# Sums by a scan over a scan, and a division by a seed from ScalarE and one step of Newton's, in a two-layer WKV and mixture-of-experts kernel

## The chip, the core and the metric

The kernel runs on one core of a Trainium2 chip. The engines named here are TensorE (PE in the rows; PEld is its loading of weights), VectorE (DVE), ScalarE (ACT), GpSimd (POOL) and SyncE (SP), with the DMA queues beside them. Each engine works off its own instructions in their order, and engines wait for each other by semaphores. The metric is the device time of one execution in microseconds.

## The reference

The input x has 4 x 512 tokens of 512 channels; two layers follow each other, each `x = x + ffn(wkv(x, side))`. The WKV part works on keys and values k = v = `side`, with a decay for each channel and batch:

```python
ek, ekv = exp(min(k, 30)), exp(min(k, 30)) * v
# a_t = a_(t-1) * decay + ekv_t, and the same for ek; once forward, once in reverse over the 512 tokens
num = nf + nb - ekv + euk * v          # euk = exp(min(u + k, 30))
den = df + db - ek + euk
base = sigmoid(r) * (num / maximum(den, 1e-8))
out = base * (0.8 + 0.2 * tf)          # tf: one number for each batch
```

The feed-forward part adds a shared expert and the two best of 8 experts (layer 0) or 14 (layer 1) for each token, each `silu(x W1) * (x W3)` and then `W2`, with an inner width of 352.

## The kernel before, in words

A WKV unit is one batch and 128 of the channels: channels on the partitions, 512 tokens along the free axis. There are 32 units, 16 for each layer. A unit's steps on VectorE are the parts 1 to 7 of `wkv_part`: part 1 scans `ek` forward and in reverse (two scans, L746 and L747), part 2 adds both (L751), parts 3 and 4 do the same for `ekv` (L746, L747, L753), part 5 takes the maximum with 1e-8 (L757) and the reciprocal of the first half (L759), part 6 the reciprocal of the second half, and part 7 multiplies it all (L762, into `ratio`). ScalarE makes `ek` and `euk` (L490, L491, `exps`). GpSimd clamps both (L390, L393, `clamp`), makes the products with v (L400, L402, `products`), and adds the unit's own term to the denominator (L412, `add_den`) and to the numerator (L418, `add_num`).

The feed-forward part works in half-units of 128 tokens and one half of the shared expert: 32 turns for each layer, one half-unit each. TensorE transposes g (GT), does the up-projection of the half-unit two turns ahead (`h`), and the down-projection (`Y`); each projection splits its operands in a high and a low part. ScalarE makes the high part of g (`gTh`, L526) and the Silu (`g`, L522), VectorE the gate product (L814) and the low parts (`gTl`, L784; `xTl`, L776). Behind the turns come the slots, each 128 tokens of one chosen expert: 39 in layer 0 and 45 in layer 1. The tokens are gathered ahead by GpSimd's indirect DMAs, and the results, copied from PSUM by ScalarE (L547, the copy of Y), are added to the output by indirect DMAs that follow each other one by one. Slots without tokens stand first, in both kernels.

The WKV units are woven into this by two tables of points, `FOUR` and `SIX` (L239), three points in each turn of layer 0, two in each of layer 1. Units 0 to 3 stand ahead of the turns, with the splits of the first weights (`static_lo`, L789) between them; units 4 to 7 go by `FOUR` (one unit in four points, 1.33 turns), units 8 to 15 by `SIX` (one unit in six points, two turns: the paired turns), units 16 to 24 in layer 0's slots (one unit in four slots, which the text calls the quarters of a unit), units 25 to 31 in layer 1's turns (one unit in three turns). The parts stand in the order of each engine as the code is written; nothing is planned while it runs.

## Time and profile before

| | us |
|---|---|
| median of 3 runs | 1279.03 (1275.66 to 1279.66) |
| profiled execution | 1281.26 |
| its span | 1279.2 |
| TensorE busy | 1053.2 (82%) |
| VectorE busy | 876.8 (69%) |
| GpSimd busy | 565.1 (44%) |
| ScalarE busy | 504.9 (39%) |

The span is the time from the first to the last instruction; 2.06 us of the profiled execution lie around it. Busy shares are means over stages with different limits, so a stage is read by its own window. The granted clock is the share of full speed that TensorE was given. In a timeline the bracket behind a row holds the idle time of the engine ahead of the instruction, and what ended it.

### The profile page before, as it was taken

The page shows a single profiled execution, that of the slowest core. Times are in us where ns is not written, and L with a number is a line of the kernel's source. Part 1 is how long each engine was busy: PE and PEld are TensorE (multiplying, and loading weights), DVE is VectorE, ACT ScalarE, POOL GpSimd, SP SyncE. Part 2 cuts the span into 40 slices and gives each one's busy share as a digit, 9 for nine tenths or more (in the row PEclk, how much of TensorE's full clock was granted, in tenths as well). Part 3 has the DMA queues.
Part 4 walks back from the last instruction along what each step waited for, and adds up shares of the span by engine and source line. Part 5 has one row for each costly group of instructions (what it writes and reads, how often), then busy time and mean ns, then how long its engine had stood idle before and what let it go on. Part 6 is the DMA issues. An engine that isn't in the chain of part 4 may idle for free.

```text
span 1279.2 us, 20772 instructions
## 1 busy us (share of the span) xinstructions
PE 1053.2 (82%) x6015; PEld 968.6 (76%) x6016; DVE 876.8 (69%) x1051; ACT 504.9 (39%) x767; POOL 565.1 (44%) x408
## 2 busy tenths in 40 slices
PE   1067798889985899998984899999795999999991
PEld 0066688889874788896973899999684999999981
DVE  7979999995675878667972687882774564322471
ACT  3113442443225354345543334332225464433571
POOL 7746544552023777775741144430013443444322
PEclk9998788898996899999995999999896999999997
DMA  5401111101138655446567011110138787754686
GB/s 193 155 25 42 35 40 50 50 30 37 42 127 278 153 114 122 84 83 182 131 159 234 26 50 42 46 46 26 36 113 292 189 247 186 175 94 88 150 235 181
DMA packets 49842, 146.73 MB, mean 115 GB/s; under 512 B 7248, under 2 KB 7248, under 8 KB 49744
## 3 DMA queue, kind: packets, MB, share of 16 engines
q1 hardware_dynamic: 28368, 93.19, 20.7%
q0 software_dynamic: 21376, 52.44, 20.6%
q8 instruction: 37, 0.61, 0.2%
...
## 4 chain that ended last, share of the span: by engine, by line
PE 52%; DVE 20%; DMA 9%; issue 8%; ACT 4%; POOL 2%; DVEq 1%; ACTq 1%; SPq 1%; POOLq 0%; PEldq 0%
PE h L1162 10%; PE h L1163 10%; PE h L1164 10%; PE Y L1182 5%; DVE bwd L747 5%; PE Y L1178 4%; PE Y L1179 4%; DMA xacc_raw<-in_wts 4%; DVE fwd L746 3%; DVE rec L759 3%; PE GT L1170 2%; DMA x_d<-xacc_raw,slot_i 2%; PE XT L1153 2%; PE XT L1193 2%; DMA x_d<-yb,slot_i 2%
## 5 line engine op out<-in xcount | busy, mean ns | idle before, releaser
L1162 PE MATMUL h<-w_hi,xTh 128*128 128x352 f32 x1112 | 386.4, 348 | 26.3 <-DVE xTl L776 20.0
L1163 PE MATMUL h<-w_lo,xTh 128*128 128x352 f32 x1112 | 373.3, 336 | 0.0
L1164 PE MATMUL h<-w_hi,xTl 128*128 128x352 f32 x1112 | 372.1, 335 | 0.0
L1162 PEld LDWEIGHTS h<-w_hi,xTh 128*128 128x128 f32 x1112 | 223.0, 201 | 30.8 <-DVE xTl L776 22.2
L1163 PEld LDWEIGHTS h<-w_lo,xTh 128*128 128x128 f32 x1112 | 222.9, 200 | 0.0
L1164 PEld LDWEIGHTS h<-w_hi,xTl 128*128 128x128 f32 x1112 | 221.7, 199 | 0.0
L432 POOL DMA_INDIRECT bTs<-base_d,slot_i x84 | 98.7, 1175 | 199.3 <-DVE slot_i L987 166.6
L1178 PE MATMUL Y<-w_hi,gTh 128*128 128x512 f32 x417 | 164.9, 396 | 9.6 <-ACT gTh L526 9.6
L784 DVE TENSOR_TENSOR gTl<-GT,gTh 128x384 fp32r<-128x384 f32 x148 | 82.3, 556 | 128.4 <-ACT gTh L526 126.6
L1179 PE MATMUL Y<-w_lo,gTh 128*128 128x512 f32 x417 | 164.3, 394 | 0.0
L1182 PE MATMUL Y<-w_hi,gTl 128*128 128x512 f32 x417 | 123.8, 406 | 35.7 <-DVE gTl L784 35.6
L806 DVE TENSOR_TENSOR w_lo<-xacc_raw,w_hi x60 | 103.0, 1741 | 64.2 <-ACT w_hi L569 57.2
L814 DVE TENSOR_TENSOR g<-g,h 128x352 f32<-128x352 f32 x148 | 76.6, 517 | 101.5 <-PE h L1164 80.0
L1182 PEld LDWEIGHTS Y<-w_hi,gTl 128*128 128x128 f32 x417 | 78.5, 192 | 59.8 <-DVE gTl L784 43.8
L522 ACT ACTIVATE g<-h 128x352 f32<-128x352 f32 x148 | 67.9, 459 | 126.8 <-PE h L1164 124.7
L759 DVE RECIPROCAL rec<-rec 128x256 f32<-128x256 f32 x64 | 112.0, 1749 | 1.2
L526 ACT ACTIVATE gTh<-GT 128x384 fp32r<-128x384 f32 x148 | 71.8, 485 | 91.1 <-PE GT L1170 74.1
L1170 PE MATMUL GT<-ident,g 128*128 128x128 f32 x444 | 78.2, 287 | 31.5 <-DVE gTl L784 16.0
L569 ACT ACTIVATE w_hi<-xacc_raw x60 | 82.6, 1411 | 42.0 <-issue 24.0
L1178 PEld LDWEIGHTS Y<-w_hi,gTh 128*128 128x128 f32 x417 | 78.3, 188 | 24.1 <-issue 12.3
L1170 PEld LDWEIGHTS GT<-ident,g 128*128 128x128 f32 x444 | 57.9, 147 | 48.7 <-issue 38.1
L1179 PEld LDWEIGHTS Y<-w_lo,gTh 128*128 128x128 f32 x417 | 78.3, 188 | 12.5
...
## 6 DMA issues: line engine op xcount, KB each, us to landing
...
```

The lines of the kernel that those rows point to most:

```text
L432: nc.gpsimd.indirect_dma_start(xs[s % AHEAD_X], None, base_d[:, :], bass.IndirectOffsetOnAxis(ap=slot_i[:, s:s + 1], axis=0)).then_inc(xs_ ...
L569: nc.scalar.activation(w_hi[:, ds(at + lo, hi - lo)], xacc_raw[:, ds(at + (RAW1 + lo), hi - lo)], ACT.Copy).then_inc(up_hi[l] if p < UPP e ...
L759: link(nc.vector.reciprocal(rec[:, half], rec[:, half]))
L784: nc.vector.tensor_tensor(gTl[:, :], GT[:, 0:FC * P], gTh[:, :].bitcast(f32), ALU.subtract).then_inc(gT_lo, 1)
L806: nc.vector.tensor_tensor(w_lo[:, ds(at + lo, hi - lo)], xacc_raw[:, ds(at + (RAW1 + lo), hi - lo)], w_hi[:, ds(at + lo, hi - lo)].bitcast ...
L1162: nc.tensor.matmul(ps_[par][:, 0:F], hi, w_hi[:, at:at + F], start=(c == 0), stop=False)
L1163: nc.tensor.matmul(ps_[par][:, 0:F], hi, w_lo[:, at:at + F], start=False, stop=False)
L1164: last = nc.tensor.matmul(ps_[par][:, 0:F], lo, w_hi[:, at:at + F], start=False, stop=(c == C - 1))
L1170: last = nc.tensor.transpose(GT[:, j * P:(j + 1) * P], g[par][:, j * P:(j + 1) * P], ident[:, :])
L1178: nc.tensor.matmul(Y[:, :], hi, w_hi[:, at(j):at(j) + D], start=(first and j == 0), stop=False)
L1179: nc.tensor.matmul(Y[:, :], hi, w_lo[:, at(j):at(j) + D], start=False, stop=False)
L1182: last = nc.tensor.matmul(Y[:, :], gTl[:, j * P:(j + 1) * P], w_hi[:, at(j):at(j) + D], start=False, stop=(last_of and j == FC - 1))
```

## The change

The sum of a forward and a reverse scan becomes one scan over another. With a the forward scan, the reverse scan runs over a times (1 - decay^2), and begins with a's last value; its result is the sum of both, the term of the token itself counted once. The factor `rest` = 1 - decay^2 is made once at the start, and ScalarE multiplies by it (`scale_sum`). The two additions (parts 2 and 4 of before) and the tile `bwd` fall away. The reciprocal becomes a seed, exp(-ln(den)), from ScalarE (`seed`), and one step of Newton's on VectorE: `rec = (den * seed - 2) * seed`, whose sign is taken up by a negative `sfac`.

The parts are numbered anew: 1 and 2 are the forward scans of `ek` and `ekv`, 3 and 4 the scans over them, 5 the maximum, 6 the step of Newton's, 7 as before. ScalarE gets `scale_sum` behind parts 1 and 2 and `seed` behind part 5, and the exponentials of the next unit stand directly behind the seed. GpSimd's code stays.

```diff
-        FOUR, SIX = ((1, 2), (3, 4), (5,), (6, 7)), ((1,), (2,), (3,), (4,), (5,), (6, 7))
+        FOUR, SIX = ((1, 2), (3,), (5, 4), (6, 7)), ((1,), (2,), (3,), (5,), (4,), (6, 7))
...
+            def scale_sum(n, par, part):
+
+                if part == 1:
+                    act.wait_ge(den_fwd, n + 1)
+                    act.wait_ge(kv, n + 1)
+                    act.sem_inc(act_on, 1)
+                    nc.scalar.activation(ek[par][:, :], rec[:, :], ACT.Copy, scale=flat_rest[:, ds(n, 1)]).then_inc(den_scaled, 1)
+                elif part == 2:
+                    act.wait_ge(num_fwd, n + 1)
+                    act.sem_inc(act_on, 1)
+                    nc.scalar.activation(ekv[:, :], fwd[:, :], ACT.Copy, scale=flat_rest[:, ds(n, 1)]).then_inc(num_scaled, 1)
+
+            def seed(n, par):
+
+                act.wait_ge(den_ok, n + 1)
+                nc.scalar.activation(ek[par][:, :], rec[:, :], ACT.Ln).then_inc(log_den, 1)
+                act.wait_ge(log_den, n + 1)
+                nc.scalar.activation(ek[par][:, :], ek[par][:, :], ACT.Exp, scale=-1.0).then_inc(seeded, 1)
...
                     for m in range(NP):
                         static_hi(m)
+                    seed(0, 0)
                     exps(2, 0)
+                    start_unit(1)
...
+                def scale_point(h, point):
+                    n, some = turn_parts(l, h, point)
+                    for i in some:
+                        scale_sum(n, n % 2, i)
+                        if i == 5:
+                            seed(n, n % 2)
+                            if n + 1 < NW:
+                                exps(n + 1, (n + 1) % 2)
+
                 def turn(h):
 
                     split_g(h + U[l])
+                    scale_point(h, 0)
                     for t in range(2, NT):
                         if split_in[t] == h:
                             split_tile(l, t)
+                    scale_point(h, 1)
                     if h + 2 < HALVES:
                         silu(h + (U[l] + 2), h % 2)
+                    scale_point(h, 2)
                     for kind, t in through[h]:
                         part(l, kind, t)
-                    for point in range(3):
-                        n, some = turn_parts(l, h, point)
-                        if 3 in some and n + 1 < NW:
-                            exps(n + 1, (n + 1) % 2)
...
                     split_g(s + u0)
+                    for i in mid:
+                        scale_sum(n, w_par, i)
                     if x_of:
                         split_slot(l, s + 3, 1 - par)
+                    if seeds:
+                        seed(n, w_par)
+                        exps(n + 1, 1 - w_par)
...
+                    for i in end:
+                        scale_sum(n, w_par, i)
                     copy_y(l, s, k % YB, first)
...
+                QUARTER = (dict(end=(1,)), dict(mid=(2,)), dict(seeds=True), {})
...
-                        if s % 4 == 2:
-                            exps(NW // 2 + 1 + s // 4, (s // 4 + 1) % 2)
...
+                if part == 1:
+                    if not (isinstance(n, int) and n == 0):
+                        dve.wait_ge(wkv, n)
+                    dve.wait_ge(min_k, n + 1)
+                    nc.vector.tensor_tensor_scan(rec[:, :], dec_n.to_broadcast([P, T]), ek[par][:, :], 0.0,
+                                                 ALU.mult, ALU.add).then_inc(den_fwd, 1)
                 elif part == 2:
-                    nc.vector.scalar_tensor_tensor(rec[:, :], bwd[:, 1:T + 1], dec_n, fwd[:, :], ALU.mult, ALU.add).then_inc(den_sum, 1)
...
+                    dve.wait_ge(kv, n + 1)
+                    nc.vector.tensor_tensor_scan(fwd[:, :], dec_n.to_broadcast([P, T]), ekv[:, :], 0.0,
+                                                 ALU.mult, ALU.add).then_inc(num_fwd, 1)
+                elif part in (3, 4):
+
+                    f, scaled, known, sums = ((rec, ek[par], den_scaled, den_sum), (fwd, ekv, num_scaled, num_sum))[part - 3]
+                    dve.wait_ge(known, n + 1)
+                    nc.vector.tensor_tensor_scan(f[:, 0:T - 1][:, ::-1], dec_n.to_broadcast([P, T - 1]), scaled[:, 0:T - 1][:, ::-1],
+                                                 f[:, T - 1:T], ALU.mult, ALU.add).then_inc(sums, 1)
+                elif part == 5:
+                    dve.wait_ge(den, n + 1)
+                    nc.vector.tensor_scalar(rec[:, :], rec[:, :], 1e-8, None, ALU.max).then_inc(den_ok, 1)
+                elif part == 6:
+
+                    dve.wait_ge(seeded, n + 1)
+                    link(nc.vector.tensor_tensor(rec[:, :], rec[:, :], ek[par][:, :], ALU.mult))
+                    link(nc.vector.scalar_tensor_tensor(rec[:, :], rec[:, :], 2.0, ek[par][:, :], ALU.subtract, ALU.mult))
...
             for c in range(C):
-                for part in range(1, 8):
+                for part in (1, 2, 3, 5, 4):
                     wkv_part(c, c % 2, c, part)
                 for m in (range(NP), range(NP, 2 * NP - 1), range(2 * NP - 1, 2 * NP), ())[c]:
                     static_lo(m)
+                for part in (6, 7):
+                    wkv_part(c, c % 2, c, part)
```

The next pairs of blocks show the order of instructions, first of before, then of the changed kernel, whose lines have other numbers (L789 and L793 are its forward scans, L799 the scans over them, L803 the maximum, L807 and L808 the step of Newton's, L811 the ratio, L504 and L508 the scaled copies, L513 and L515 Ln and Exp, L495 and L496 the exponentials). A scan is printed there as SCALAR_TENSOR_TENSOR.

VectorE, unit 0, ahead of the turns, before:

```order
L746 SCALAR_TENSOR_TENSOR fwd<-dec,ek 128x512
L747 SCALAR_TENSOR_TENSOR bwd<-dec,ek 128x512
L751 SCALAR_TENSOR_TENSOR rec<-bwd,dec,fwd 128x512
L746 SCALAR_TENSOR_TENSOR fwd<-dec,ekv 128x512
L747 SCALAR_TENSOR_TENSOR bwd<-dec,ekv 128x512
L753 SCALAR_TENSOR_TENSOR fwd<-bwd,dec,fwd 128x512
L757 TENSOR_SCALAR rec<-rec 128x512
L759 RECIPROCAL rec<-rec 128x256 x2
L762 SCALAR_TENSOR_TENSOR ratio<-fwd,osc,rec 128x512
L789 TENSOR_TENSOR w_lo<-xacc_raw,w_hi 128x1408 x2
L789 TENSOR_TENSOR w_lo<-xacc_raw,w_hi 128x1536
```

and now:

```order
L789 SCALAR_TENSOR_TENSOR rec<-dec,ek 128x512
L793 SCALAR_TENSOR_TENSOR fwd<-dec,ekv 128x512
L799 SCALAR_TENSOR_TENSOR rec<-dec,rec,ek 128x511
L803 TENSOR_SCALAR rec<-rec 128x512
L799 SCALAR_TENSOR_TENSOR fwd<-dec,fwd,ekv 128x511
L838 TENSOR_TENSOR w_lo<-xacc_raw,w_hi 128x1408 x2
L838 TENSOR_TENSOR w_lo<-xacc_raw,w_hi 128x1536
L807 TENSOR_TENSOR rec<-rec,ek 128x512
L808 SCALAR_TENSOR_TENSOR rec<-rec,ek 128x512
L811 SCALAR_TENSOR_TENSOR ratio<-fwd,osc,rec 128x512
```

The numerator's second scan and the splits of the weights (`w_lo`) now stand between the maximum and the step of Newton's.

VectorE in the paired turns, from the second to the first half of a unit (g and `gTl` are the gate product and g's low part, `xTl` the low part of a tile, the addition into `xacc_raw` that of the shared expert), before:

```order
L753 SCALAR_TENSOR_TENSOR fwd<-bwd,dec,fwd 128x512
L757 TENSOR_SCALAR rec<-rec 128x512
L759 RECIPROCAL rec<-rec 128x256
L814 TENSOR_TENSOR g<-g,h_0 128x352
L759 RECIPROCAL rec<-rec 128x256
L762 SCALAR_TENSOR_TENSOR ratio<-fwd,osc,rec 128x512
L770 SCALAR_TENSOR_TENSOR bTs<-bTs,ratio 128x512
L784 TENSOR_TENSOR gTl<-GT,gTh 128x384
L746 SCALAR_TENSOR_TENSOR fwd<-dec,ek 128x512
L747 SCALAR_TENSOR_TENSOR bwd<-dec,ek 128x512
L776 TENSOR_TENSOR xTl<-bTs,xTh 128x512
L751 SCALAR_TENSOR_TENSOR rec<-bwd,dec,fwd 128x512
```

and now:

```order
L863 TENSOR_TENSOR g<-g,h_0 128x352
L807 TENSOR_TENSOR rec<-rec,ek 128x512
L808 SCALAR_TENSOR_TENSOR rec<-rec,ek 128x512
L811 SCALAR_TENSOR_TENSOR ratio<-fwd,osc,rec 128x512
L819 SCALAR_TENSOR_TENSOR bTs<-bTs,ratio 128x512
L833 TENSOR_TENSOR gTl<-GT,gTh 128x384
L789 SCALAR_TENSOR_TENSOR rec<-dec,ek 128x512
L825 TENSOR_TENSOR xTl<-bTs,xTh 128x512
L793 SCALAR_TENSOR_TENSOR fwd<-dec,ekv 128x512
L863 TENSOR_TENSOR g<-g,h_1 128x352
L869 TENSOR_TENSOR xacc_raw<-xacc_raw,Y 128x512
L799 SCALAR_TENSOR_TENSOR rec<-dec,rec,ek 128x511
```

One scan stands where two stood ahead of `xTl`, and the first row behind the gate product now needs ScalarE's seed.

ScalarE in the paired turns, a turn in which the exponentials are made, with the semaphores that a row waits for, before:

```order
L526 ACTIVATE gTh<-GT 128x384 [waits gT_ps]
L522 ACTIVATE g<-h_0 128x352 [waits h1_ps]
L500 ACTIVATE bTs<-XT 128x512 [waits x_lo,xT_ps]
L490 ACT_TABLE_LOAD [waits wkv]
L490 ACTIVATE ek<-kb 128x512 [waits k_in1]
L491 ACTIVATE euk<-kb,ul 128x512
L526 ACTIVATE gTh<-GT 128x384 [waits gT_ps]
L518 ACTIVATE xTh<-bTs 128x512 [waits h3_ps,bT_sb]
```

and now:

```order
L550 ACTIVATE gTh<-GT 128x384 [waits gT_ps]
L513 ACT_TABLE_LOAD
L513 ACTIVATE ek<-rec 128x512 [waits den_ok]
L515 ACT_TABLE_LOAD
L515 ACTIVATE ek<-ek 128x512 [waits log_den]
L495 ACTIVATE ek<-kb 128x512 [waits wkv,k_in0]
L496 ACTIVATE euk<-kb,ul 128x512
L546 ACT_TABLE_LOAD
L546 ACTIVATE g<-h_0 128x352 [waits h1_ps]
L524 ACTIVATE bTs<-XT 128x512 [waits x_lo,xT_ps]
```

The exponentials moved from behind the Silu `g<-h_0` to ahead of it, and Ln and Exp with a load each stand before them; the load ahead of Ln waits for nothing, Ln waits for the maximum (`den_ok`).

## Rows read from the trace of the kernel before

**Rows 1.** Windows: us; busy (instructions) of PE, PEld, DVE, ACT, POOL; clock; DMA.

```profile
190.00:290.00 100.00, 87.17 (x468) 81.38 (x467) 92.68 (x91) 38.36 (x59) 54.53 (x40) 0.87 0.13 44
725.00:840.00 115.00, 113.79 (x702) 106.20 (x702) 94.31 (x107) 47.93 (x78) 50.60 (x35) 1.00 0.13 47
```

**Rows 2.** Lines by form: busy us, mean ns; idle before, releasers.

```profile
L759 DVE RECIPROCAL rec<-rec 128x256 f32<-128x256 f32 x64 | 112.0, 1749 | 1.2
...
L490 ACT ACT_TABLE_LOAD x27 | 34.6, 1283 | 0.5
...
L751 DVE SCALAR_TENSOR_TENSOR rec<-bwd,dec,fwd 128x512 f32<-128x512 f32 x32 | 37.7, 1178 | 0.3
...
L753 DVE SCALAR_TENSOR_TENSOR fwd<-bwd,dec,fwd 128x512 f32<-128x512 f32 x32 | 25.0, 780 | 0.3
```

**Rows 3.** Chain of waits: start us, us, what.

```profile
186.12 1.28 ACT L490
...
279.14 1.28 ACT L490
```

**Rows 4.** Timeline of VectorE, paired turns of layer 0: start us, us, instruction.

```profile
209.65 2.31 DVE L747 TENSOR_TENSOR_SCAN bwd<-dec,ek 128x512 f32<-128x512 f32 x1
...
212.00 1.57 DVE L776 TENSOR_TENSOR xTl<-bTs,xTh 128x512 fp32r<-128x512 f32 x1
...
214.15 0.51 DVE L814 TENSOR_TENSOR g<-g,h 128x352 f32<-128x352 f32 x1
...
214.58 0.68 DVE L820 TENSOR_TENSOR xacc_raw<-xacc_raw,Y 128x512 f32<-128x512 f32 x1
...
216.67 1.19 DVE L747 TENSOR_TENSOR_SCAN bwd<-dec,ekv 128x512 f32<-128x512 f32 x1
...
219.03 0.42 DVE L757 TENSOR_SCALAR rec<-rec 128x512 f32<-128x512 f32 x1
...
224.35 0.69 DVE L770 SCALAR_TENSOR_TENSOR bTs<-bTs,ratio 128x512 f32<-128x512 f32 x1
...
226.52 0.56 DVE L784 TENSOR_TENSOR gTl<-GT,gTh 128x384 fp32r<-128x384 f32 x1 [1.48 <-ACT gTh L526]
```

**Rows 5.** Timeline of ScalarE, ahead of the first turn and in paired turns.

```profile
80.12 1.28 ACT L522 ACT_TABLE_LOAD   x1
82.50 0.46 ACT L522 ACTIVATE g<-h 128x352 f32<-128x352 f32 x1 [1.10 <-PE h L1164]
...
204.32 1.28 ACT L490 ACT_TABLE_LOAD   x1
205.61 0.63 ACT L490 ACTIVATE ek<-kb 128x512 f32<-128x512 f32 x1
```

**Rows 6.** Timeline of GpSimd, the same paired turns.

```profile
214.38 1.27 POOL L412 TENSOR_TENSOR rec<-rec,euk 128x512 f32<-128x512 f32 x1 [0.47 <-DVE rec L751]
```

**Rows 7.** Timeline of VectorE, units alone and the first turns.

```profile
9.01 1.66 DVE L746 TENSOR_TENSOR_SCAN fwd<-dec,ek 128x512 f32<-128x512 f32 x1 [0.88 <-POOL ek L390]
...
74.42 0.75 DVE L762 SCALAR_TENSOR_TENSOR ratio<-fwd,osc,rec 128x512 f32<-128x512 f32 x1
...
89.14 1.22 DVE L746 TENSOR_TENSOR_SCAN fwd<-dec,ek 128x512 f32<-128x512 f32 x1
...
152.82 0.75 DVE L762 SCALAR_TENSOR_TENSOR ratio<-fwd,osc,rec 128x512 f32<-128x512 f32 x1
```

**Rows 8.** Timeline of ScalarE, copies of Y in slots 8 to 11.

```profile
457.11 0.69 ACT L547 ACTIVATE yb<-Y,slot_w 128x512 f32<-128x512 f32 x1 [3.50 <-PE Y L1182]
...
463.76 0.69 ACT L547 ACTIVATE yb<-Y,slot_w 128x512 f32<-128x512 f32 x1 [3.51 <-DMA x_d<-yb,slot_i]
...
471.88 0.69 ACT L547 ACTIVATE xacc_raw<-Y,slot_w 128x512 f32<-128x512 f32 x1 [2.39 <-PE Y L1182]
...
481.32 0.69 ACT L547 ACTIVATE xacc_raw<-Y,slot_w 128x512 f32<-128x512 f32 x1 [3.55 <-PE Y L1182]
```

**Rows 9.** Timeline of VectorE, slot 10.

```profile
465.98 4.00 DVE L747 TENSOR_TENSOR_SCAN bwd<-dec,ek 128x512 f32<-128x512 f32 x1
```

62 lines of the change are left out of this document (27 added, 35 removed).

## The prediction, made before the changed kernel ran

> **What bounds the kernel now.** I read the windows of the busy time by stage first, then the groups of instructions by line and form, the chain of waits, and last the timelines of VectorE, ScalarE and GpSimd. The windows [rows 1] tell two kinds of turns apart. In layer 1, TensorE is busy 113.79 of 115 us at a granted clock of 1.00: there only TensorE counts. In layer 0, where WKV units are worked off beside the shared half-units, VectorE is busy 92.68 of 100 us while TensorE has 87.17 at a granted clock of 0.87. The work of TensorE there is 0.87 x 0.87 = 76 of 100 us at full clock, so VectorE sets the pace. The chain of waits shows the same pattern once per unit: from 186.12 to 279.14 are five units, 18.6 us each [rows 3]. The groups [rows 2] name what a unit costs VectorE: two reciprocals at 1749 ns, two additions at 1178 and 780, and the four scans.
>
> **What is removed and added.** VectorE loses per unit 2 x 1.75 + 1.18 + 0.78 = 5.5 us. It gains a product of two 128x512 tiles and a subtract-and-multiply. Neither form stands in the trace; the nearest rows are the shared addition (0.68) [rows 4] and the last WKV step (0.75) [rows 7], so 1.4 us. Net -4.1 of VectorE's time per unit. The number of scans stays four, and one scan takes from 1.19 us alone to 2.31 beside GpSimd [rows 4]. ScalarE gains two scaled copies, Ln and Exp (0.63 each, the row of the exponential) and one table load more (three instead of two, at 1.28) [rows 2, 5]: +3.8 us per unit, where its own share was 38 of 100 us [rows 1]. GpSimd's instructions are the same.
>
> The point is not the sum but the chain: before, VectorE divided by itself; now the divisor goes VectorE, GpSimd, VectorE (max), ScalarE (Ln, load, Exp), VectorE. And in ScalarE's order the seed is followed by the next unit's two exponentials, a load, and the Silu for which VectorE's next gate product waits, which stands ahead of the two Newton steps. So I follow one unit in the paired turns (two turns a unit, 8 units in layer 0), from the end of the denominator's second scan, with durations from [rows 4 to 7]:
> GpSimd's addition, 1.27 after a gap of 0.15 [rows 6]: 1.4. Max 0.42: 2.0. Ln: its load has no wait, and in before a load runs ahead of the wait of its activation (load at 80.12, activation only at 82.50, after a wait on TensorE [rows 5]); so Ln ends at 2.7. Load 1.28 and Exp 0.63: 4.6. Two exponentials: 5.8. Load 1.28: 7.1. Silu 0.46: 7.5. Gate 0.51: 8.1. Product, Newton, ratio (0.68 + 0.75 + 0.75): 10.2. The tile's finish 0.69, the split of g 0.56: 11.4. First scan, beside GpSimd's products of the next unit: 2.3, so 13.7. Split of the tile, 1.57 beside GpSimd [rows 4], less for the part where GpSimd has ended: 14.5. Numerator's scan 1.19: 15.7. Gate and shared addition 0.51 + 0.68, less overlaps: 16.7 (an estimate, starts of neighbours lie up to 0.1 closer than the durations). Second scan 1.19, less the same: 17.6.
> So 17.6 against 18.6: -1.0, times 8 units = **-8**. VectorE would wait some 4 us in each such period. With all three scans beside an idle GpSimd the period is 15.6, with all beside a busy one 19.9: between -24 and +10 for this term.
>
> In the first turns of layer 0 four units go from 89.14 to 153.57, 16.1 us each [rows 7], with a unit every 1.33 turns. The same chain applies, less a third of the turn's own work (3.9 us with the split of the tile at 0.9: -1.3) and, in half of the units, without load, Silu and gate between seed and Newton (-2.2, so -1.1 on average): 15.2, -0.9 a unit. But here before also loses time to GpSimd and ScalarE, which I follow only roughly; unit by unit with the same rows I come to -2.7. I take -1.5, times 4 = **-6** (from -11 to -3).
>
> Ahead of the turns four units stand alone from 9.01 to 75.17 [rows 7], with the splits of the first weights between them. VectorE saves 4.1 per unit. Against it: it now waits for GpSimd's addition (1.4), which was hidden under the numerator's scans, and for Ln, load, Exp (2.6, or 3.9 where the first load is not ahead), of which the numerator's second scan and the weights' splits hide all in unit 0 and most in units 1 and 2. I take -1.3 a unit: **-5** (from -10 to -1).
>
> In layer 0's slots a steady slot takes 6.65 (457.11 to 463.76), and there VectorE has room. But the next two take 8.12 and 9.44 [rows 8]: in slot 10 the denominator's reverse scan was held 4.00 us beside GpSimd [rows 9] and stood ahead of the split of g that TensorE needs. Now only one scan stands there, and in slot 11 one instead of two. That is up to 1.5 + 2.8 = 4.3 in these two, and less in each of the other quarters; the reciprocal leaves the third slot. Against it, the third slot's ScalarE gets Ln, load, Exp and a load ahead of its copy of Y (3.8), and the next unit's exponentials and a load moved from the first slot (2.5): 6.3 us, where it idled 3.5 ahead of that copy [rows 8]. The copy comes 2.8 us later; the copy is due only when TensorE has done the next up-projection, and the next slot's 3.5 us take it up. I take **-5** (from -12 to +5, the latter if the late copies reach the scatters that end the layer).
>
> Layer 1's turns: a unit has three turns there, and TensorE is the bound [rows 1]. The 5.6 us of ScalarE from max to Silu lie inside one turn and have the next as reserve: 0. Layer 1's slots hold no WKV: 0.
>
> **A rule that speaks against it.** The row: the load at 204.32 is followed by the exponential at 205.61, 1.29 us later [rows 5], and the mean of 27 loads is 1283 ns [rows 2]. The Trainium skill ("ScalarE: Activation LUTs", section "What ACT_TABLE_LOAD costs") counts 1.28 for the load and another 1.38 for a drain, about 2.66 for every change of set. By that rule the two loads on the chain above would add 2.8 us a unit, and the paired turns would be 20.4 instead of 17.6, slower than now; the row shows no drain between load and activation, so I do not count it. The same page ("Table sets: the hidden batching unit") names a set that holds both exp and ln, by which the seed would need one load; the built order has a load ahead of Ln and another ahead of Exp, so that saving of 1.28 is not had here.
>
> **The sum.** The profiled execution took 1281.26 us (span 1279.2 and 2.06 around it). -8 - 6 - 5 - 5 = -24: 1257.3. It lies 2.2 above the median of the three runs, so by their measure **1255 us**. With the terms' bounds taken as independent, 1238 to 1272.
>
> **Rivals.**
> *VectorE's load alone decides.* If the seed is always early, a paired period falls until TensorE sets it: VectorE 0.927 x 18.6 - 4.1 = 13.1, TensorE 0.76 x 18.6 = 14.1, so -4.5 x 8 = -36, and with the far ends of the others (-10, -11, -10) 1212. For it: VectorE is that full. Against it: the chain above holds more than 4 us in which VectorE has nothing it may do, as its order is fixed.
> *The gain is given back at the end of the layer.* The slots end in scatters that follow each other one by one; if ScalarE's late copies push them by about as much as the turns gain (19), the time is that of before, 1279. For it: the scatter waits for the copy, and GpSimd has the clamps of the next unit, now later, ahead of it. Against it: only the last units of the slots count for this.
> *ScalarE becomes the bound, and the kernel slower.* Place: the third slot of each of the 9 units, and the paired turns. Price: 2.8 us overshoot each, if the next slot does not take it up, 25 us; the first load behind its wait makes a paired period 18.9, +0.3 x 8 = +2; the other terms shrink to -6 together. +21: 1300. It decides from the point where the overshoot exceeds the 3.5 us of the next slot, that is if the max of the denominator is 0.7 us later than I reckon. By the 2.66 of the Trainium skill (the section on what a load costs, above) the two loads there would make the overshoot 5.6, and this would be the case; the row above speaks against it.
>
> **How the numbers follow.** Chances: forecast 0.61, VectorE's load 0.12, given back 0.09, ScalarE the bound 0.18. A difference of 0.3% (3.8 us) is about what a measurement of this kernel can tell from none. Faster 0.73, same 0.09, slower 0.18. The range for 8 in 10: 1228 to 1284, with part of the first rival below and most of the last above it.
>
> **What would show it.** Right: the windows of layer 0's paired turns at 17 to 18 us a unit, VectorE's busy share there down from 93 to about 75%, its idle time before the gate product with Silu as the releaser; table loads up by one a unit, still 1.28 us each; slots 10 and 11 near 7; layer 1's turns unchanged. Wrong: the gate product not waiting (first rival), copies of Y late in the third slot with TensorE idle behind them, or a gap between a load and its activation (last rival).

## The result, and the profile after

The changed kernel takes 1269.23 us, the kernel before 1277.01 (medians of 20 runs each). The ratio is 0.9934, with a 95% interval from 0.9915 to 0.9954: a gain of 8 us, 0.7%. The forecast was 1255. The direction and the range hold; the size is a third of the forecast.

The profiled execution after took 1269.33 us, its span is 1267.6, that is 11.6 less than the span before. (The execution profiled before lay 4.2 us above the median of the 20 runs, the one after 0.1, so 4 us of these 11.6 are chance between executions; single stages, read from the same two traces, share it.) Busy times of the page after:

```profile
PE 1038.5 (82%) x6015; PEld 948.4 (75%) x6016; DVE 748.2 (59%) x988; ACT 629.2 (50%) x933; POOL 561.2 (44%) x408
```

VectorE has 129 us less work than before, ScalarE 124 more. The windows that answer to [rows 1]:

```profile
190.00:290.00 100.00, 84.20 (x491) 74.73 (x490) 67.85 (x85) 60.91 (x90) 53.87 (x38) 0.98 0.12 40
725.00:840.00 115.00, 109.39 (x672) 101.13 (x672) 77.50 (x94) 63.55 (x101) 50.36 (x33) 1.00 0.13 46
```

In layer 0's paired turns VectorE falls from 92.68 to 67.85 of 100 us, and no engine is full. In layer 1's turns TensorE, full before (113.79 of 115), now idles 5.6 us. So VectorE was relieved in the first window and little of that time was won, and a stage that was TensorE's alone was damaged.

The groups that answer to [rows 2] (busy us, mean ns; idle before, releasers):

```profile
L513 ACT ACT_TABLE_LOAD x32 | 41.1, 1283 | 0.6
L515 ACT ACT_TABLE_LOAD x32 | 41.1, 1283 | 0.6
...
L807 DVE TENSOR_TENSOR rec<-rec,ek 128x512 f32<-128x512 f32 x32 | 28.2, 882 | 8.5 <-ACT ek L515 8.5
L808 DVE SCALAR_TENSOR_TENSOR rec<-rec,ek 128x512 f32<-128x512 f32 x32 | 27.9, 870 | 1.1
```

L513 is the logarithm, L515 the seed; each has a load of its own, 1283 ns as before. The step of Newton's costs 0.88 + 0.87 in the mean, not 0.68 + 0.75: in the paired turns each takes 0.69, in layer 1's turns, beside GpSimd's clamp and its addition to the numerator, 0.98 to 1.56.

Read as starts of the same instruction in both timelines (the ratio of a unit, the copies of Y, layer 1's first x), the 11.6 us come apart like this:

| stage | before | after | other runs, same code here | difference | forecast |
|---|---|---|---|---|---|
| start to the ratio of unit 3 | 74.42 | 71.97 | 71.4 to 72.4 | -2.4 | -5 |
| units 4 to 7 | 78.40 | 70.17 | 69.8 to 70.6 | -8.2 | -6 |
| units 8 to 15 (paired turns) | 145.62 | 144.00 | 144.0 | -1.6 | -8 |
| layer 0's last turns, to copy 0 | 99.31 | 95.74 | 93.7 to 94.8 | -3.6 | (in the line above) |
| layer 0's slots, copy 0 to copy 38 | 273.78 | 271.55 | 273.2 to 276.0 | -2.2 | -5 |
| copy 38 to layer 1's first x | 16.34 | 18.54 | 12.5 to 20.5 | +2.2 | 0 |
| layer 1's turns, first x to first copy of Y | 285.18 | 287.88 | 287.9 to 290.5 | +2.7 | 0 |
| layer 1's slots and the end | 306.15 | 307.75 | 304.9 to 309.6 | +1.6 | 0 |

The fourth column holds those of f_slot_seed_late, g_clamp_late, n_gate_behind_split, p_two_more_loads and p2_small_silu (all below) that leave the stage as it is in the changed kernel. It shows what one trace can tell: the gains up to copy 0 and the loss in layer 1's turns stand out, while in the slots, behind copy 38 and at the end the difference is no larger than the scatter of equal code. Copy 0 of the slots comes 15.9 us earlier than before, where the forecast had 19. So most of what is missing was not won, or was lost again, behind copy 0.

A paired unit after, on VectorE: the first row is the reverse scan from whose end the forecast counted, then max, the gate product, and the ratio.

```profile
203.89 1.27 DVE L799 TENSOR_TENSOR_SCAN rec<-dec,rec,ek 128x511 f32<-128x511 f32 x1
...
206.64 0.43 DVE L803 TENSOR_SCALAR rec<-rec 128x512 f32<-128x512 f32 x1 [1.03 <-POOL rec L417]
...
212.62 0.52 DVE L863 TENSOR_TENSOR g<-g,h 128x352 f32<-128x352 f32 x1 [4.36 <-ACT g L546]
...
214.50 0.75 DVE L811 SCALAR_TENSOR_TENSOR ratio<-fwd,osc,rec 128x512 f32<-128x512 f32 x1
```

And on ScalarE, from the logarithm to Silu:

```profile
207.10 0.63 ACT L513 ACTIVATE ek<-rec 128x512 f32<-128x512 f32 x1 [1.13 <-DVE rec L803]
207.75 1.28 ACT L515 ACT_TABLE_LOAD   x1
209.04 0.63 ACT L515 ACTIVATE ek<-ek 128x512 f32<-128x512 f32 x1
...
210.83 1.28 ACT L546 ACT_TABLE_LOAD   x1
212.12 0.47 ACT L546 ACTIVATE g<-h 128x352 f32<-128x352 f32 x1
```

From the end of the reverse scan (205.16) it is 1.9 us to the end of max, 4.5 to that of the seed, 7.4 to Silu's, 8.0 to the gate's, 10.1 to the ratio's. The forecast had 2.0, 4.6, 7.5, 8.1 and 10.2. The chain is the one that was forecast, and VectorE waits 4.36 us in it. What that chain is worth, and what it does in the other stages, is what the experiments are about.

### The profile page after: what moved, and what is told of

It is laid out like the page before. It is cut to its first block, busy times and chain, and to the rows that moved or that the text cites. A ratio compares the mean times of both kernels' runs of the same rounds, so it can differ in the third digit from the quotient of the medians.

```text
span 1267.6 us, 20843 instructions
## 1 busy us (share of the span) xinstructions
PE 1038.5 (82%) x6015; PEld 948.4 (75%) x6016; DVE 748.2 (59%) x988; ACT 629.2 (50%) x933; POOL 561.2 (44%) x408
## 4 chain that ended last, share of the span: by engine, by line
PE 30%; DVE 19%; DMA 17%; issue 16%; ACT 8%; POOL 7%; ACTq 1%; DVEq 1%; SPq 0%; POOLq 0%
PE h L1214 5%; PE h L1215 5%; PE h L1216 5%; DMA out_x<-xacc_raw,slot_i 5%; DMA x_d<-yb,slot_i 4%; DMA out_x<-yb,slot_i 4%; PE Y L1234 3%; DVE fwd L793 3%; PE Y L1230 3%; PE Y L1231 3%; POOL rec L417 2%; DMA x_d<-xacc_raw,slot_i 2%; DVE rec L799 2%; DMA xacc_raw<-in_wts 2%; PE GT L1222 1%
## 5 line engine op out<-in xcount | busy, mean ns | idle before, releaser
L1214 PE MATMUL h<-w_hi,xTh 128*128 128x352 f32 x1112 | 376.6, 339 | 16.8 <-DVE xTl L825 8.6
L1215 PE MATMUL h<-w_lo,xTh 128*128 128x352 f32 x1112 | 363.8, 327 | 0.0
L1216 PE MATMUL h<-w_hi,xTl 128*128 128x352 f32 x1112 | 363.2, 327 | 0.0
L1214 PEld LDWEIGHTS h<-w_hi,xTh 128*128 128x128 f32 x1112 | 215.3, 194 | 21.7 <-DVE xTl L825 11.1
L1215 PEld LDWEIGHTS h<-w_lo,xTh 128*128 128x128 f32 x1112 | 215.1, 193 | 0.3
L1216 PEld LDWEIGHTS h<-w_hi,xTl 128*128 128x128 f32 x1112 | 214.0, 192 | 0.0
L863 DVE TENSOR_TENSOR g<-g,h 128x352 f32<-128x352 f32 x148 | 75.9, 513 | 189.8 <-ACT g L546 114.2
L1230 PEld LDWEIGHTS Y<-w_hi,gTh 128*128 128x128 f32 x417 | 79.0, 190 | 43.7 <-issue 31.2
L417 POOL TENSOR_TENSOR rec<-rec,euk 128x512 f32<-128x512 f32 x32 | 46.6, 1458 | 110.0 <-DVE rec L799 110.0
```

The costliest lines, as they stand in the source:

```text
L863: nc.vector.tensor_tensor(g[par][:, 0:F], g[par][:, 0:F], h3[par][:, 0:F], ALU.mult).then_inc(g_sb, 1)
L1214: nc.tensor.matmul(ps_[par][:, 0:F], hi, w_hi[:, at:at + F], start=(c == 0), stop=False)
L1215: nc.tensor.matmul(ps_[par][:, 0:F], hi, w_lo[:, at:at + F], start=False, stop=False)
L1216: last = nc.tensor.matmul(ps_[par][:, 0:F], lo, w_hi[:, at:at + F], start=False, stop=(c == C - 1))
L1230: nc.tensor.matmul(Y[:, :], hi, w_hi[:, at(j):at(j) + D], start=(first and j == 0), stop=False)
```

## The experiments

The theory: the missing gain was lost in the fixed orders of ScalarE and VectorE. The logarithm, the seed and the next exponentials stand ahead of Silu, the gate product waits for Silu, and what stands behind the gate waits too. The rivals: the new waits of the scan over a scan are the price; GpSimd's clamp and scatters are; the table loads cost more than their row. All ratios are against the kernel before, timed on the same chip.

### a_silu_first

```diff
-                    scale_point(h, 1)
+                    late = 5 in turn_parts(l, h, 1)[1]
+                    if not late:
+                        scale_point(h, 1)
                     if h + 2 < HALVES:
                         silu(h + (U[l] + 2), h % 2)
+                    if late:
+                        scale_point(h, 1)
```

> Only ScalarE's order in the paired turns of layer 0 (units 8 to 15) and in the turns of layer 1 changes: in the turn that holds a unit's seed, the Silu two half-units ahead is issued before the logarithm, the seed and the next unit's exponentials, and no longer behind them. The theory that ScalarE's fixed order is what was mis-sized (Silu waits behind 5.6 us of seed and exponentials): VectorE's gate product no longer waits for Silu (4.4 us in each paired unit of layer 0 before, up to 5.8 in layer 1), layer 1's turns get back the 4.5 us that they lost against the kernel before, and the paired units fall from 18.0 to about 17.3; 1269 becomes about 1260. The rival that the waits of the scan over a scan set these stages: nothing changes, 1267 to 1271. If Silu's own wait for TensorE now holds the seed up, the Newton steps wait instead and the time is 1269 to 1274.

Measured: 1244.6 us, ratio 0.9709 (0.9675 to 0.9743). That is 36 us under the kernel before and 25 under the changed one (29 by the two ratios), more than was expected. The paired turns, first on VectorE (the gate product and the first product of the step of Newton's), then on ScalarE:

```profile
218.46 0.49 DVE L867 TENSOR_TENSOR g<-g,h 128x352 f32<-128x352 f32 x1
219.99 0.69 DVE L811 TENSOR_TENSOR rec<-rec,ek 128x512 f32<-128x512 f32 x1 [1.04 <-ACT ek L515]
```

```profile
214.84 0.46 ACT L546 ACTIVATE g<-h 128x352 f32<-128x352 f32 x1
215.32 1.28 ACT L513 ACT_TABLE_LOAD   x1
217.38 0.63 ACT L513 ACTIVATE ek<-rec 128x512 f32<-128x512 f32 x1 [0.78 <-DVE rec L807]
```

Silu runs while ScalarE would have waited for max anyway; the gate waits no more, the step of Newton's 1.04 us. A paired unit takes 15.83 us instead of 17.87, and TensorE is busy 66.7 of 70 us in the window from 190 to 260. Copy 0 comes at 364.62 instead of 381.88, and from layer 1's first x to its first copy of Y it is 281.7 us instead of 287.9. One edit on ScalarE's order gives 17 us in layer 0's turns and 6 in layer 1's. The expectation had the paired units at 17.3, too long by 1.5: the step of Newton's waits 1.04 us for the seed where the gate had waited 4.4 for Silu. The granted clock does not carry the gain: in the window from 190 to 260 it was 0.95 here and 0.98 in the changed kernel, from 660 to 960 0.88 and 0.92.

### d_scan_only and c_division_only: each part alone

```diff
                 elif part == 6:
-                    dve.wait_ge(seeded, n + 1)
-                    link(nc.vector.tensor_tensor(rec[:, :], rec[:, :], ek[par][:, :], ALU.mult))
-                    link(nc.vector.scalar_tensor_tensor(rec[:, :], rec[:, :], 2.0, ek[par][:, :], ALU.subtract, ALU.mult))
+                    dve.wait_ge(den_ok, n + 1)
+                    for half in (slice(0, T // 2), slice(T // 2, T)):
+                        link(nc.vector.reciprocal(rec[:, half], rec[:, half]))
```

> One part of the change alone: the sums stay a scan over a scan with ScalarE's two scaled copies, and the division goes back to VectorE (two reciprocals of 1.75 us instead of the logarithm, the exponential and the two Newton steps); the factor's sign is turned back with it. VectorE has 2.1 us more per unit than in the changed kernel, ScalarE 1.3 us of activations and one table load less. The theory that ScalarE's chain of the seed costs what is missing: in the paired turns of layer 0 the wait of 4.4 us ahead of the gate product goes and a unit takes about 15.5 to 16.5 us instead of 18.0 (8 units, -12 to -20), the 9 us at the end of layer 0's slots and the 4.5 us in layer 1's turns come back; in all 1240 to 1255. The rival that the waits of the scan over a scan (scaled copies, products moved) set the period: paired units stay at 18 or more, the losses at the end of the layer remain, and the time is 1268 to 1280.

(The seed's two activations are gone, and the factor's sign is turned back.)

Measured: 1243.8 us, ratio 0.9716 (0.9686 to 0.9745). A paired unit takes 16.40 us, copy 0 to copy 38 takes 266.8, layer 1's turns 281.0. The scan over a scan, in the changed kernel's order, gains 36 us without the new division; the rival that its waits set the period falls.

```diff
-                    nc.vector.tensor_tensor_scan(rec[:, :], dec_n.to_broadcast([P, T]), ek[par][:, :], 0.0,
-                                                 ALU.mult, ALU.add).then_inc(den_fwd, 1)
+                    scans(dec_n, ek[par])
...
+                    nc.vector.scalar_tensor_tensor(rec[:, :], bwd[:, 1:T + 1], dec_n, fwd[:, :], ALU.mult, ALU.add).then_inc(den_sum, 1)
...
             def scale_sum(n, par, part):
 
+                return
```

> The other part of the change alone: the division by ScalarE's seed and one step of Newton's in the changed kernel's order (Silu behind the seed), the sums as before (two scans from zero and an addition of 1.18 or 0.78 us, no scaled copies on ScalarE). The theory that the seed's place ahead of Silu sets the paired turns: the order max, logarithm, seed, exponentials, Silu, gate is the same, VectorE has 2 us more per unit than in the changed kernel, so a paired unit takes 18 to 20 us (18.6 in the kernel before) and layer 1's turns lose 4 to 5 us as in the changed kernel: 1272 to 1285, that is the division by itself gains nothing against the kernel before (1277). The rival that the sums matter little and the division is what brought the 8 us: 1266 to 1271.

Measured: 1301.1 us, ratio 1.0148 (1.0096 to 1.02): 23 us slower than before, worse than expected. The paired units are within what was expected (19.1 us), on VectorE:

```profile
219.96 0.42 DVE L807 TENSOR_SCALAR rec<-rec 128x512 f32<-128x512 f32 x1
...
225.94 0.52 DVE L867 TENSOR_TENSOR g<-g,h 128x352 f32<-128x352 f32 x1 [4.89 <-ACT g L548]
```

The same wait as in the changed kernel, behind more work: max starts at 219.96, behind both scans of the numerator, where the scan over a scan lets it run as soon as GpSimd's addition is done. The slots take 287.6 us (273.8 before), which the expectation had not counted, and layer 1's stages lose too. So the sums gain and the division, ordered like this, loses. The two do not simply add up: -36 and +23 are -13, and the change gives -8.

### f_slot_seed_late and g_clamp_late: layer 0's slots

```diff
-                    if seeds:
-                        seed(n, w_par)
-                        exps(n + 1, 1 - w_par)
                     if silu_of:
                         split_w(l, s + 2, UP_PIECES, ahead)
...
                     copy_y(l, s, k % YB, first)
+                    if seeds:
+                        seed(n, w_par)
+                        exps(n + 1, 1 - w_par)
...
-dict(mid=(5,)), dict(mid=(6,), end=(7,)))
+dict(mid=(5,)), dict(end=(6, 7)))
...
                             add_num(n)
+                        else:
                             clamp(n + 1, (n + 1) % 2)
```

> Only layer 0's slots change: in the third slot of each unit ScalarE issues the logarithm, the seed and the next exponentials behind the copy of Y instead of ahead of the weights' split, Silu and that copy; the Newton steps and the ratio move to the end of the fourth slot, and GpSimd's clamp of the next unit moves one slot on. The theory that the late copies and splits of the third slot cost the 9 us between slot 31 and the start of layer 1: they come back, 1269 becomes about 1260, and ScalarE's copies of Y follow each other evenly in slots 32 to 38. If instead the late slots are set by the chain of scatters (each waits for the one before to land): 1267 to 1270, with the copies moved and the start of layer 1 where it was.

Measured: 1289.1 us, ratio 1.0065 (1.0043 to 1.0087): a miss for both. The copies of Y are not evened; the fourth slot of each unit becomes 9 to 11 us long. There, ScalarE first, then TensorE:

```profile
662.70 0.69 ACT L572 ACTIVATE yb<-Y,slot_w 128x512 f32<-128x512 f32 x1 [3.50 <-PE Y L1235]
...
668.31 0.47 ACT L551 ACTIVATE gTh<-GT 128x384 fp32r<-128x384 f32 x1
```

```profile
669.25 0.77 PE L1231 MATMUL Y<-w_hi,gTh 128*128 128x512 f32 x1 [6.26 <-ACT gTh L551]
```

ScalarE idles 3.5 us for TensorE ahead of the copy, then the 5 us of seed and exponentials stand ahead of the next high part of g, and TensorE waits 6.26 us. The idle time of ScalarE lies ahead of the copy, while TensorE works; behind the copy it is TensorE that waits.

The second takes only the last two lines of that diff, the clamp one slot later.

> Only GpSimd's order in layer 0's slots changes: the clamp of the next unit's exponentials, which waits for ScalarE's late exponentials, stands one slot later, so it no longer stands ahead of the next scatter in the third slot. The theory that the loss at the end of the slots comes from GpSimd held by this clamp (2.2 us a unit there): 2 to 6 us come back, 1263 to 1267. The theory that ScalarE's late Silu and copy of Y cost it: nothing, 1268 to 1271.

Measured: 1273.0 us, ratio 0.9951 (0.9932 to 0.9971), copy 0 to copy 38 in 273.6 us against 271.6: nothing won, as equal slots take 271.6 to 276.0. The clamp's place on GpSimd is not the cause.

### h_turns_seed_slots_recip and k_slot_silu_first

```diff
-                        seed(n, w_par)
                         exps(n + 1, 1 - w_par)
...
                     for part in mid:
-                        wkv_part(n, w_par, q, part)
+                        wkv_part(n, w_par, q, part, True)
```

(With True, part 6 takes the two reciprocals of d_scan_only. The order of the turns is that of a_silu_first, here and in the next kernels down to s_recip_exps_late.)

> a_silu_first, and in layer 0's slots alone the division by VectorE's reciprocals (9 units of 32; one small product sets the sign of their factor). The theory that the seed and the exponentials ahead of the weights' split, Silu and the copy of Y cost the slots what d_scan_only gained there (copy 0 to copy 38 in 266.8 us against 271.6 in the changed kernel): the turns as in a_silu_first (copy 0 at 364.6), the slots in 267, the rest as in a_silu_first; 1244.6 becomes about 1238. If the slots' gain in d_scan_only came from another phase of the turns and not from the division: 1243 to 1246.

Measured: 1237.6 us, ratio 0.9673 (0.9629 to 0.9718), as expected. Copy 0 comes at 363.3, copy 38 265.9 us later. In the slots the reciprocal is the better division, by 8 us against a_silu_first (274.1). This is clear of the scatter: the four runs with reciprocals and the exponentials not behind the copy of Y take 261.6 to 266.8 us, the nine with scan over scan and the seed ahead of that copy 271.6 to 276.7.

```diff
                         silu(s + (u0 + 2), par)
+                    if seeds:
+                        seed(n, w_par)
+                        exps(n + 1, 1 - w_par)
                     for i in end:
```

(The same lines ahead of the weights' split are gone.)

> a_silu_first, and in the third slot of a unit in layer 0's slots ScalarE issues the logarithm, the seed and the next exponentials between Silu and the copy of Y, where it idles 3.5 us (in f_slot_seed_late they stood behind that copy and TensorE waited 6.3 us for the high part of g once in each unit). The theory of the in-order queue: 5.0 us of seed, loads and exponentials meet 3.5 us of idle time, so the copy of Y and the high part of g come 1.6 us late instead of 4 to 8, copy 0 to copy 38 takes 267 to 271 us instead of 274.1 in a_silu_first, 1238 to 1242. If the splits and Silu of the third slot were not what was late: 1243 to 1248.

Measured: 1245.0 us, ratio 0.9734 (0.9681 to 0.9786), copy 0 to copy 38 in 275.6 us: a miss. The fourth slot comes out longer, mostly at 5 to 6 us instead of 4 to 5, but the third stays at 8 to 11, and the first slot of the next unit takes 8 to 11 us too; there, on ScalarE:

```profile
468.30 0.72 ACT L504 ACTIVATE ek<-rec,rest 128x512 f32<-128x512 f32 x1 [6.38 <-POOL ekv L405]
468.92 0.67 ACT L571 ACTIVATE xacc_raw<-Y,slot_w 128x512 f32<-128x512 f32 x1
```

The scaled copy waits for GpSimd's product, and the copy of Y stands behind it.

### r_scaled_copy_behind_y

```diff
+                    copy_y(l, s, k % YB, first)
                     for i in end:
                         scale_sum(n, w_par, i)
-                    copy_y(l, s, k % YB, first)
```

> k_slot_silu_first, and in the first slot of a unit in layer 0's slots ScalarE issues the scaled copy of the denominator's forward scan behind the copy of Y and no longer ahead of it. In k_slot_silu_first the third slot came out as expected (5 to 6 us apart, where a_silu_first had 4 to 11), but the first slot took 10.1 us: there the scaled copy waited 6.4 us for GpSimd's product, which stood behind a scatter, and the copy of Y behind it. The theory that this wait of the scan over a scan keeps the slots long: copy 0 to copy 38 goes from 275.6 us to 267 to 271, 1238 to 1242 in all. The rival that the wait moves on (VectorE's reverse scan waits for the later scaled copy, and the split of g stands behind it): 274 to 277, 1243 to 1248.

Measured: 1245.7 us, ratio 0.975 (0.9703 to 0.9797), copy 0 to copy 38 in 276.7 us. (The expectation names the third slot as mended; it was the fourth.) The rival held: of the first slots all but one fall to 6.5 to 7.3 us, and the second ones, 5 to 9 in k_slot_silu_first, grow to 7 to 11.

### t_slot_exps_early and s_recip_exps_late

```diff
                         split_slot(l, s + 3, 1 - par)
+                    if seeds:
+                        exps(n + 1, 1 - w_par)
...
                     if seeds:
                         seed(n, w_par)
-                        exps(n + 1, 1 - w_par)
```

(On k_slot_silu_first.)

> k_slot_silu_first, with the next unit's exponentials alone moved: in the third slot of a unit they stand right behind the split of the slot's x, ahead of the weights' split and Silu, while logarithm and seed stay between Silu and the copy of Y. The theory that the seed costs the slots by making the exponentials late (GpSimd's clamp waits 2.1 to 2.5 us for them, the next scatters and the next unit's products stand behind it): copy 0 to copy 38 falls from 275.6 us to 266 to 269, 1237 to 1240 in all. The rival that the seed's own 3.8 us (logarithm, seed, two loads) and the Newton steps that wait for it ahead of the split of g cost it: 272 to 277, 1243 to 1247.

Measured: 1239.8 us, ratio 0.9706 (0.9679 to 0.9732), but copy 0 to copy 38 in 273.9 us, so by the stage that it was made for the rival held. The rest of the 5 us between the medians of the two kernels came from stages that the edit leaves alone (copy 38 to copy 39 in 293.1 us, 295.9 in k_slot_silu_first); the intervals of the two ratios overlap, and I count it to nothing.

```diff
                     copy_y(l, s, k % YB, first)
+                    if seeds:
+                        exps(n + 1, 1 - w_par)
```

(On h_turns_seed_slots_recip, whose exponentials stood ahead of the weights' split.)

> h_turns_seed_slots_recip (reciprocals in the slots), with the next unit's exponentials alone moved: in the third slot behind the copy of Y instead of ahead of the weights' split. No seed stands in these slots. The theory of late exponentials: the slots lose what the seed cost them, copy 0 to copy 38 grows from 265.9 us to 271 to 276, 1243 to 1248 in all. The rival that the seed's own time is what costs: 265 to 268, 1236 to 1240.

Measured: 1252.1 us, ratio 0.9791 (0.9762 to 0.9821), copy 0 to copy 38 in 283.5 us, 17.5 more than in h_turns_seed_slots_recip and more than expected. So both theories hold a part. Exponentials behind the copy of Y cost a lot; this place is later than that of the changed kernel, where they stand right behind the seed, so it bounds their price there and does not measure it. GpSimd's waits from 400 to 630 (total, times, longest), first of s_recip_exps_late, whose clamp waits for them, then of h_turns_seed_slots_recip, where that wait is not in the list and the scatter waits for the copy of Y:

```profile
POOL ek L395 <- ACT ek L495: 22.8, 6, 4.8
```

```profile
POOL x_d L447 <- ACT xacc_raw L571: 12.3, 6, 4.0
```

With early exponentials the seed's own time still costs 8 us (273.9 against 265.9): TensorE's first wait in the list for that stretch, t_slot_exps_early first, h_turns_seed_slots_recip behind it:

```profile
PE Y L1235 <- ACT gTh L550: 10.7, 5, 4.3
```

```profile
PE Y L1240 <- ACT gTh L550: 3.8, 3, 1.4
```

### n_gate_behind_split: who carries it in layer 1

```diff
-                    if h + 1 < HALVES:
+                    if l == 0 and h + 1 < HALVES:
                         gate(h + (U[l] + 1), (h + 1) % 2)
...
                     split_g(h + U[l])
+                    if l and h + 1 < HALVES:
+                        gate(h + (U[l] + 1), (h + 1) % 2)
```

> The changed kernel, with VectorE's order alone changed and in layer 1's turns alone: the gate product of the next half-unit stands behind the fourth scan, the tile's finish and the split of g, not at the turn's start ahead of them; ScalarE's order stays (seed and exponentials ahead of Silu). From the first x of layer 1 to the first copy of Y in its slots the changed kernel takes 287.9 us, the kernel before 285.2, a_silu_first 281.7. The theory that the 6 us between them are carried by VectorE's queue (the gate waits 5.6 us for Silu, and the split of g that TensorE needs in this turn stands behind it): 282 to 284, in all about 1264. The rival that ScalarE's queue carries them itself (the next x and the high part of g stand behind the late Silu on ScalarE): 286 to 288, in all 1267 to 1270.

Measured: 1261.0 us, ratio 0.9876 (0.982 to 0.9932); layer 1's turns take 282.0 us instead of 287.9. The ratio's interval meets that of the changed kernel, but the stage does not: with the changed kernel's code it takes 287.9 to 290.5. VectorE's order alone gives back nearly all of what the late Silu cost there. In the changed kernel, VectorE at a seed of layer 1:

```profile
774.54 0.43 DVE L803 TENSOR_SCALAR rec<-rec 128x512 f32<-128x512 f32 x1 [1.03 <-POOL rec L417]
780.53 0.52 DVE L863 TENSOR_TENSOR g<-g,h 128x352 f32<-128x352 f32 x1 [5.56 <-ACT g L546]
```

The gate's own consumer, TensorE's transposes, comes a turn later, and could have waited. The scan, the finish of a tile and the low part of g stood behind it, and for the low parts TensorE waits. Its waits in layer 1's turns, in all, times and longest, are in the changed kernel

```profile
PE Y L1234 <- DVE gTl L833: 9.2, 4, 4.9
PE h L1214 <- DVE xTl L825: 4.4, 3, 1.5
```

and with the gate moved the first is left at

```profile
PE Y L1236 <- DVE gTl L833: 7.9, 2, 4.5
```

and the second is gone from the list: 1.3 and 4.4 us, together 5.7 us of idle time less, where the stage became 5.9 shorter.

### p_two_more_loads and p2_small_silu: the price of a load on that chain

```diff
                             seed(n, n % 2)
+                            if 2 * C <= n < NW // 2:
+                                nc.scalar.activation(spare[:, :], tf[:, :], ACT.Tanh)
```

> The changed kernel, with one small Tanh of 128x4 elements, whose result nobody reads, between the seed and the next exponentials of units 8 to 15: a table load for it and one for the exponentials behind it, on the chain from max to Silu. The theory that this chain sets the paired turns one for one, and that a change of tables costs the 1.28 us of its row and no more: a unit goes from 17.87 to about 20.6 (2 x 1.28 and the small activation), copy 0 of the slots from 381.9 to about 404, the time to about 1291. If a change of tables costs 2.66 us: 23.4 a unit and 1313. If the loads were hidden beside other work: 17.9 and 1269.

Measured: 1270.2 us, ratio 0.9935 (0.9903 to 0.9966), a paired unit 17.96: no load came.

```profile
209.09 0.63 ACT L516 ACTIVATE ek<-ek 128x512 f32<-128x512 f32 x1
209.62 0.19 ACT L657 ACTIVATE spare<-tf 128x4 f32<-128x4 f32 x1
209.72 0.62 ACT L496 ACTIVATE ek<-kb 128x512 f32<-128x512 f32 x1
```

The Tanh adds 0.10 us ahead of the next exponential, and the unit grows by 0.09. The Trainium skill, "ScalarE: Activation LUTs", section "Table sets: the hidden batching unit", lists tanh in the set of exp; these rows agree. With Silu for Tanh:

> p_two_more_loads again with a small Silu of 128x4 elements in place of the small Tanh, since Tanh needed no table load behind Exp (the unit grew by 0.09 us, from 17.87 to 17.96, with 0.10 us more from the logarithm to Silu). Silu and Exp alternate with loads in every trace here, so two loads more now stand between the seed and the next exponentials of units 8 to 15. One for one by the row of 1.28 us: 17.87 becomes 20.5 to 20.6, copy 0 from 381.9 to about 403, about 1290 in all. At 2.66 us a change of tables: 23.3 a unit, about 1312.

Measured: 1294.5 us, ratio 1.0125 (1.0092 to 1.0157), a paired unit 20.78.

```profile
218.95 1.28 ACT L657 ACT_TABLE_LOAD   x1
220.24 0.20 ACT L657 ACTIVATE spare<-tf 128x4 f32<-128x4 f32 x1
220.45 1.28 ACT L496 ACT_TABLE_LOAD   x1
221.75 0.63 ACT L496 ACTIVATE ek<-kb 128x512 f32<-128x512 f32 x1
```

From the logarithm's start to Silu's it is 7.95 us instead of 5.02, +2.93; the period grew by 2.91 (20.78 - 17.87). The chain from max to Silu sets the paired turns one for one, and a change of tables costs its row of 1.28 us and little more (2 x 1.28 and the activation's 0.20 are 2.76 of the 2.93). The Trainium skill ("ScalarE: Activation LUTs", section "What ACT_TABLE_LOAD costs") counts a drain of 1.38 us more for every change; by an estimate from its figures the chain would have grown by some 5.5 us. The activation starts 1.29 us after its load, so the measurement decides against the drain here.

### i_scan_only_silu_first and q_seed_8_units: how far it goes

i_scan_only_silu_first is d_scan_only with the order of a_silu_first.

> d_scan_only (no seed at all, reciprocals on VectorE), and the next unit's exponentials issued behind Silu in the turns as in a_silu_first. The theory that what stands ahead of Silu is the whole price: without a seed only two exponentials and one load (2.5 us) stand there, so little is left to gain: paired units from 16.4 to 15.8 to 16.4, 1243.8 becomes 1239 to 1244. If the paired units of d_scan_only are bound by VectorE's own work (13.5 us of it and 2.1 more for the reciprocals): no change, 1242 to 1245.

Measured: 1240.0 us, ratio 0.9693 (0.9648 to 0.9738), a paired unit 15.57: the late Silu cost 0.8 us a unit even without a seed.

```diff
             def seed(n, par):
+                if not (isinstance(n, int) and n < 2 * C):
+                    return
```

(VectorE takes the reciprocals for the other 24 units; the turns have the order of a_silu_first.)

> The seed only for the first 8 units (four alone, four in the first turns), VectorE's reciprocals for the other 24, Silu ahead of the exponentials in all turns, the sums as scan over scan. From the stages of the runs before: units 0 to 7 as in a_silu_first (unit 7's ratio at 142.5, against 144.3 with reciprocals), the paired turns at 15.6 us a unit as in i_scan_only_silu_first (15.8 with seeds), slots and layer 1 as in h_turns_seed_slots_recip: copy 0 at about 362.5, in all 1235 to 1238. If the stages act on each other (a queue's state left by the first turns): 1238 to 1242.

Measured: 1234.7 us, ratio 0.9681 (0.9629 to 0.9733). By the median it is the fastest of all, 42 us under the kernel before and 35 under the changed one; its interval overlaps those of h_turns_seed_slots_recip and i_scan_only_silu_first. Unit 7 is done as in a_silu_first, the paired units take 15.57, copy 0 comes at 364.7 (2 later than expected) and copy 38 261.6 us behind it. The seed is ahead only where VectorE works alone: ahead of the turns it ends unit 3 at 71.3 to 72.4 us, where reciprocals need 75.3. In units 4 to 7 it is behind (69.8 to 71.4 us against 68.8 and 69.0 in the two runs without a seed), and by copy 0 its lead is gone: i_scan_only_silu_first, which has no seed at all, has copy 0 at 364.6. So it is not shown that the seed is worth anything in the whole time.

## Why the prediction was wrong, step by step

Two steps failed in the same way: each took it that later work has a reserve that hides a wait. In layer 1's turns (term 0) it does not, and they became 2.7 us longer or more; at the end of layer 0's slots (term -5) it does not either, and 6.9 us were lost there. The terms ahead of copy 0 came to -15.9 of -19, with errors that partly cancel. The range of 1238 to 1272 for the sum is a slip too: its bounds, taken as independent, give 1236 to 1276.

- **Units alone, -5; measured -2.4, or -3.1 from the first scan on, which starts 0.68 later than before (9.69 against 9.01).** One wait was left out. Max waits 1.45 us for GpSimd's addition, as forecast, and the step of Newton's up to 1.45 for the seed; but the numerator's first scan, which now follows the denominator's at once, also waits for GpSimd's product, 1.09 to 1.18 us in each of the four units:

```profile
62.12 2.27 DVE L793 TENSOR_TENSOR_SCAN fwd<-dec,ekv 128x512 f32<-128x512 f32 x1 [1.09 <-POOL ekv L405]
```

  From the first scan to the ratio of unit 3, 65.4 us before and 62.3 after, d_scan_only needs 66.1 (its two waits for GpSimd, 1.09 and 1.45 us a unit, outweigh the two additions saved), c_division_only 63.2.
- **First turns, -6; measured -8.2.** Within its bounds (from -11 to -3).
- **Paired turns, "17.6 against 18.6: -1.0, times 8 units"; measured -1.6, or -5.2 with the turns behind them.** The chain of 17.6 was nearly exact: 17.87, the gate waiting 4.36 us for Silu as forecast. The other side of the difference failed: 18.6 was read from five units of the chain of waits [rows 3] and used for all eight, while the first two of them took 16.57 and 16.65 us before. In these two VectorE did not wait for the high part of g; in the other six it waited 0.5 to 1.7 us for it, as in the last row of [rows 4]. The mean before is 18.20. And unit 8 took 18.75 after. Part of the rest appears in the turns behind unit 15 (-3.6), where TensorE had more left to do in the kernel before (busy 81.5 us in that window at a clock of 0.89, after 75.9 at 0.90).
- **Slots, -5; measured -2.2, and by the other runs with the same code -0.6 to +2.2, that is nothing that can be told.** It failed in its part "the next slot's 3.5 us take it up". The early slots do so: the late copy in the third slot and the short slot behind it, after (copies of Y in slots 8 to 11, as [rows 8]):

```profile
440.09 0.68 ACT L571 ACTIVATE yb<-Y,slot_w 128x512 f32<-128x512 f32 x1
...
444.97 0.69 ACT L571 ACTIVATE yb<-Y,slot_w 128x512 f32<-128x512 f32 x1 [2.98 <-PE Y L1234]
...
452.15 0.67 ACT L571 ACTIVATE xacc_raw<-Y,slot_w 128x512 f32<-128x512 f32 x1
...
459.99 0.69 ACT L571 ACTIVATE xacc_raw<-Y,slot_w 128x512 f32<-128x512 f32 x1 [1.60 <-PE Y L1234]
```

  Slots 10 and 11 took 7.18 and 7.84 where they had 8.12 and 9.44, about as forecast. But at the end nothing takes it up: from copy 31 to copy 38 it is 49.5 us after, 42.5 before and 43.7 in d_scan_only. Of the 6.9 us lost there 5.2 lie in the last third and fourth slot (9.38 and 6.38 us, before 6.62 and 3.91, in d_scan_only 6.23 and 4.89). TensorE has no up-projection left there and stands still until the high part of g comes, behind the late Silu:

```profile
644.60 0.77 PE L1230 MATMUL Y<-w_hi,gTh 128*128 128x512 f32 x1 [3.97 <-ACT gTh L550]
```

  The other 1.9 lie in the two such slots before, where a split of weights (2.63 us) stands between the exponentials and Silu too. By h_turns_seed_slots_recip, t_slot_exps_early and s_recip_exps_late both the late exponentials and the seed's own time cost; how the 8 us split between them is left open, since moving either moved other waits too.
- **Layer 1's turns, "lie inside one turn and have the next as reserve: 0"; measured +2.7 (to +5.3 by other runs with the same code), and the step that failed outright.** The reserve is the gate's, not that of what is queued behind the gate on VectorE. n_gate_behind_split shows it: with the gate moved, and Silu as late as ever, 5.9 of the 6.2 us between the changed kernel and a_silu_first come back.
- **Copy 38 to layer 1, 0; measured +2.2.** Over all runs this gap lies between 12.3 and 20.5 us without following the edits, so I don't count it to any. The rival "given back at the end of the layer", at 19 us, is seen only in the 6.9 us of the late slots above.
- **The rival of VectorE's load** (1212) fell as the prediction said, by the chain. With Silu ahead of the seed the gate no longer waits and the period is 15.83, TensorE busy 66.7 of 70 us; the 14.1 of this rival was reached by no run (the shortest period is 15.57), and its 1212 neither.
- **The rival of ScalarE as the bound** fell for the changed kernel, though c_division_only, p2_small_silu and f_slot_seed_late come near its time (1301, 1294, 1289). One of its terms is borne out by p2_small_silu: what is added ahead of Silu lengthens a paired unit one for one.
- **The 2.66 us a load of the Trainium skill** ("ScalarE: Activation LUTs", section "What ACT_TABLE_LOAD costs") were weighed and left out of the sum, and p2_small_silu bears that out. The two loads of the built order were there: L513 and L515, 32 each. (The Trainium skill, same page, section "Table sets: the hidden batching unit", has one for ln and then exp.)
